# Query norms moved from the projected tiles to the attention scores, with one root computation for all rows

## What was changed

Query tiles are no longer rescaled. VectorE multiplies them with the rotary tables straight out of PSUM (`m1`, both halves of `m2`), GpSimd does all the sums, and ScalarE squares a tile in one instruction, whose sums by head VectorE takes. The sums of all 64 query tiles are kept (`ssq`, 256 per partition); at the start of the value tiles one root and four steps of 256 columns give 1/rms for all rows, and 16 small copies put them in the order of the attention units (`q_rstd`). There the pass for the maximum takes it as a scale for each row in place of 1.0, from a copy of 8 columns made once per batch. Key tiles are still rescaled, with the sums now on VectorE and all rotary sums on GpSimd.

```diff
--- before.py
+++ after.py
@@ -666,6 +666,9 @@
         y0 = sb("y0", [P, 4])
         vy = sb("vy", [P, 4])
         half_e = sb("half_e", [P, 4])
+
+        ssq = sb("ssq", [P, NT * GQ * 4])
+        rootq, y0q, vyq, rstdq = (squares[:, i, NT * GQ * 4 * n:NT * GQ * 4 * (n + 1)] for i in range(2) for n in range(2))
         rstd = sb("rstd", [P, 2, 4])
         rr = sb("rr", [P, 4, E])
         qvo = sb("qvo", [P, 2, 2 * E])
@@ -692,8 +695,8 @@
         ot_full, ot_done = sem("ot_full"), sem("ot_done")
         pj_full, pj_read = sem("pj_full"), sem("pj_read")
         eps_set, sq_done, root_done, rs_step = sem("eps_set"), sem("sq_done"), sem("root_done"), sem("rs_step")
-        m1_done, m2_done = sem("m1_done"), sem("m2_done")
-        rr_done = [sem(f"rr_done{i}") for i in range(2)]
+        m1_done, m2_done, rr_done = sem("m1_done"), sem("m2_done"), sem("rr_done")
+        ss_done, rootq_done, rsq_step = sem("ss_done"), sem("rootq_done"), sem("rsq_step")
         qt_full, qt_done = sem("qt_full"), sem("qt_done")
         nk_done, v_hi = sem("nk_done"), sem("v_hi")
         table_full, k0_full = sem("table_full"), sem("k0_full")
@@ -701,8 +704,9 @@
         qs_done = [sem(f"qs_done{i}") for i in range(2)]
         vs_done = [sem(f"vs_done{i}") for i in range(2)]
         LAG = 2
-        NQK = GQK * NT
+        NQ, NQK = GQ * NT, GQK * NT
         HT = NT // 2
+        HH = HD // 2
         four = lambda x: x.rearrange("p (h d) -> p h d", d=HD)
 
         def groups(eng, body):
@@ -812,6 +816,7 @@
                 for i in range(2):
                     sp.wait_ge(ks_done[i], 16 * GQ)
                     sp.wait_ge(qs_done[i], 16 * NQK // 2)
+                sp.wait_ge(rsq_step, 4 + 4 * BT)
                 pages = load_new_keys(sp, keep, table[0:1, 0:NPP], 0, keep["kg0"], k0_full)
                 for g in range(GQK + 1, GQK + GV):
                     group(g, "v", None, False, pages if g == GQK + 1 else [])
@@ -861,15 +866,17 @@
                         s = g * NT + t
                         if kind != "v":
                             a.wait_ge(pj_full, s + 1)
-                            ge(a, rs_step, 4 * s - 4)
-                            for h in range(4):
-                                sq = nc.scalar.activation(squares[:, t % 2, HD * h:HD * (h + 1)],
-                                                          pp[:, t % NP, HD * h:HD * (h + 1)], ACT.Square,
-                                                          scale=HD ** -0.5, accum_out=ss[:, t % 2, h:h + 1])
-                            sq.then_inc(sq_done, 1)
-                            a.wait_ge(sq_done, s + 1)
+                            ge(a, ss_done, s - 1)
+                            nc.scalar.activation(squares[:, t % 2, :], pp[:, t % NP, :], ACT.Square, scale=HD ** -0.5)\
+                                .then_inc(sq_done, 1)
+                        if kind == "k":
+                            a.wait_ge(ss_done, s + 1)
+                            ge(a, rs_step, 4 * (s - NQ) - 4)
                             nc.scalar.activation(root[:, t % 2, :], ss[:, t % 2, :], ACT.Sqrt, bias=eps[:, :])\
                                 .then_inc(root_done, 1)
+                        if kind == "v" and g == GQK and t == 0:
+                            a.wait_ge(ss_done, NQK)
+                            nc.scalar.activation(rootq, ssq[:, :], ACT.Sqrt, bias=eps[:, :]).then_inc(rootq_done, 1)
                         if kind == "q" and t % 2 == 1:
                             k_copy(g, t // 2)
                         if kind == "v":
@@ -909,9 +916,28 @@
                                                 table[at, :].rearrange("p (x n) -> p x n", n=BT)[:, :, n],
                                                 float(PSIZE), prowf[at, 0:1], ALU.mult, ALU.add).then_inc(at_done, 1)
 
+                def sum_squares(dst, i):
+                    nc.vector.tensor_reduce(dst, four(squares[:, i, :]), mybir.AxisListType.X, ALU.add).then_inc(ss_done, 1)
+
+                def q_roots():
+
+                    step = lambda ins, n: (ins.then_inc(rsq_step, 1), dve.wait_ge(rsq_step, n))
+                    dve.wait_ge(rootq_done, 1)
+                    step(nc.vector.reciprocal(y0q, rootq), 1)
+                    step(nc.vector.scalar_tensor_tensor(vyq, ssq[:, :], EPS, y0q, ALU.add, ALU.mult), 2)
+                    step(nc.vector.scalar_tensor_tensor(vyq, vyq, -0.5, y0q, ALU.mult, ALU.mult), 3)
+                    step(nc.vector.scalar_tensor_tensor(rstdq, vyq, 1.5, y0q, ALU.add, ALU.mult), 4)
+                    by_token = rstdq.rearrange("p (t g r) -> p t g r", g=GQ, r=4)
+                    by_head = keep["q_rstd"][:, :].rearrange("p (t b g) -> p t b g", b=BT, g=GQ)
+                    for b in range(BT):
+                        for r in range(4):
+                            nc.vector.tensor_copy(by_head[S * r:S * (r + 1), :, b, :],
+                                                  by_token[S * b:S * (b + 1), :, :, r]).then_inc(rsq_step, 1)
+
                 def body(g, kind):
                     if isinstance(g, int) and g == GQK:
                         v_rows()
+                        q_roots()
                     z = 0 if kind == "q" else 1
                     for t in range(NT):
                         s, i = g * NT + t, t % 2
@@ -919,40 +945,48 @@
                             dve.wait_ge(v_hi, s - GQK * NT + 1)
                             nc.vector.tensor_tensor(vo[:, i, 1, :], pp[:, t % NP, :], vo[:, i, 0, :].bitcast(F32),
                                                     ALU.subtract).then_inc(pj_read, 1)
+                        elif kind == "q":
+
+                            dve.wait_ge(sq_done, s + 1)
+                            ge(dve, rr_done, s - 1)
+                            nc.vector.tensor_tensor(four(m1[:, i, :]), four(pp[:, t % NP, :]),
+                                                    tabA[:, z, t, :].unsqueeze(1).to_broadcast([P, 4, HD]), ALU.mult)
+                            for at, of in ((0, HH), (HH, 0)):
+                                swapped = nc.vector.tensor_tensor(
+                                    four(m2[:, i, :])[:, :, at:at + HH], four(pp[:, t % NP, :])[:, :, of:of + HH],
+                                    tabB[:, z, t, at:at + HH].unsqueeze(1).to_broadcast([P, 4, HH]), ALU.mult)
+                            swapped.then_inc(pj_read, 1)
+                            sum_squares(ssq[:, :].rearrange("p (t g r) -> p t g r", g=GQ, r=4)[:, t, bass.ds(g, 1), :]
+                                        .rearrange("p o r -> p (o r)"), i)
                         else:
 
-
-                            dve.wait_ge(root_done, s + 1)
+                            sk = s - NQ
+                            dve.wait_ge(sq_done, s + 1)
+                            sum_squares(ss[:, i, :], i)
+                            dve.wait_ge(root_done, sk + 1)
                             nc.vector.reciprocal(y0[:, :], root[:, i, :]).then_inc(rs_step, 1)
-                            dve.wait_ge(rs_step, 4 * s + 1)
+                            dve.wait_ge(rs_step, 4 * sk + 1)
                             nc.vector.scalar_tensor_tensor(vy[:, :], ss[:, i, :], EPS, y0[:, :], ALU.add, ALU.mult)\
                                 .then_inc(rs_step, 1)
-                            dve.wait_ge(rs_step, 4 * s + 2)
+                            dve.wait_ge(rs_step, 4 * sk + 2)
                             nc.vector.scalar_tensor_tensor(half_e[:, :], vy[:, :], -0.5, y0[:, :], ALU.mult, ALU.mult)\
                                 .then_inc(rs_step, 1)
-                            dve.wait_ge(rs_step, 4 * s + 3)
+                            dve.wait_ge(rs_step, 4 * sk + 3)
                             nc.vector.scalar_tensor_tensor(rstd[:, i, :], half_e[:, :], 1.5, y0[:, :], ALU.add, ALU.mult)\
                                 .then_inc(rs_step, 1)
-                            dve.wait_ge(rs_step, 4 * s + 4)
-                            ge(dve, m2_done, 2 * s - 2)
+                            dve.wait_ge(rs_step, 4 * sk + 4)
+                            ge(dve, m2_done, 2 * sk - 2)
                             nc.vector.tensor_tensor(four(nn[:, i, :]), four(pp[:, t % NP, :]),
                                                     rstd[:, i, :].unsqueeze(2).to_broadcast([P, 4, HD]), ALU.mult)\
                                 .then_inc(pj_read, 1)
                         if t % 2 == 0 and more(g):
                             w_lo(g + 1, t // 2)
-                        if kind != "v":
+                        if kind == "k":
                             dve.wait_ge(pj_read, s + 1)
-                            if i == 1:
-                                ge(dve, rr_done[1], g * HT + t // 2)
+                            ge(dve, rr_done, s - 1)
                             nc.vector.tensor_tensor(four(m1[:, i, :]), four(nn[:, i, :]),
```

(41 more changed lines are left out.)

## The computation

```python
q = einsum('bsd,ed->bse', x, Wq).reshape(B, S, 32, 128)    # 32 query heads
k = ...  # 8 key heads;  v = ... # 8 value heads
rms = lambda t, w: t * rsqrt(mean(t*t, -1) + 1e-6) * w
q, k = rope(rms(q, q_norm_w), pos), rope(rms(k, k_norm_w), pos)
k_all, v_all = concat(k_cache[block_table], k), concat(v_cache[block_table], v)   # 512 + 32 keys
scores = einsum('bqhd,bkhd->bhqk', q, k_all) * 128 ** -0.5
scores = where(valid, scores, -1e30)
out = einsum('bhqk,bkhd->bqhd', softmax(scores), v_all) ... @ Wo.T
```

## Where the time went without the edit

| | us |
|---|---|
| median of 3 runs | 1675.43 |
| lowest, highest | 1674.02, 1676.36 |
| profiled execution, its own time | 1677.33 |
| profiled execution, span | 1675.3 |
| TensorE busy | 1575.6 (94%) |
| VectorE busy | 943.0 (56%) |
| ScalarE busy | 768.7 (46%) |
| GpSimd busy | 353.9 (21%) |

### One profiled run, no edit

The page is one execution under the profiler, slowest core; times in us unless marked ns, Lnnn a source line. Parts: engine busy times, 40 slices in busy tenths (PEclk is TensorE's granted clock), DMA queues, the critical chain, the costliest instruction groups (busy, mean ns, idle before and its releaser), DMA issues. The chain is left out here.

```text
span 1675.3 us, 29872 instructions
## 1 busy us (share of the span) xinstructions
PE 1575.6 (94%) x8798; PEld 1303.2 (78%) x8798; DVE 943.0 (56%) x2432; ACT 768.7 (46%) x2409; POOL 353.9 (21%) x413
## 2 busy tenths in 40 slices
PE   7799999898999999999799999999989999989999
PEld 6677776444777777888688898889879889878887
DVE  4211111512888888882576777677767767733334
ACT  2222110102655555663465666566656656633322
POOL 1100000000666655650211121112111111100000
PEclk9899999998999999999899999999999999989999
DMA  4300020102454546467888889788888888753331
GB/s 160 80 24 24 24 80 1 42 19 82 145 169 142 165 144 205 134 195 259 262 283 277 268 277 288 246 288 286 280 247 281 287 292 271 245 178 101 101 101 50
DMA packets 243557, 293.31 MB, mean 175 GB/s; under 512 B 29048, under 2 KB 184856, under 8 KB 243288
## 3 DMA queue, kind: packets, MB, share of 16 engines
q1 hardware_dynamic: 224296, 223.44, 42.8%
q0 software_dynamic: 18432, 67.12, 11.8%
q10 hardware_dynamic: 688, 1.07, 0.2%
HBM read 232.82 MB, written 58.72 MB: 174 GB/s over the span
## 5 line engine op out<-in xcount | busy, mean ns | idle before, releaser
L1320 PE MATMUL pS<-kg,qb 128*128 128x288 f32 (+1 forms) x1024 | 287.6, 404 | 27.1 <-DMA qb<-q_s 14.8
L1231 ACT ACTIVATE pr<-pr,nmax 128x544 f32<-128x544 f32 x256 | 192.0, 750 | 231.7 <-DVE nmax L1277 231.7
L1343 PEld LDWEIGHTS pO<-pT,vg 128*128 128x128 f32 x2048 | 270.8, 194 | 27.2 <-DMA vn<-v_s 14.2
L1343 PE MATMUL pO<-pT,vg 128*128 128x128 f32 x2048 | 274.7, 278 | 8.8 <-DMA vn<-v_s 8.7
L1277 DVE CUSTOM_DVE_ANT_0 pr<-pS,mask 128x544 f32<-128x544 f32 x256 | 185.6, 725 | 101.1 <-PE pS L1320 94.3
L1320 PEld LDWEIGHTS pS<-kg,qb 128*128 128x128 f32 x1024 | 178.2, 194 | 63.0 <-issue 19.0
L1045 PE MATMUL pp<-wTh_q,xh 128*128 (+1 forms) x384 | 160.9, 419 | 22.4 <-DVE kg L938 12.8
L976 POOL TENSOR_TENSOR kg<-kg,woT 128x256 f32<-128x256 f32 x160 | 151.4, 968 | 139.0 <-DVE kg L938 139.0
L1329 PE MATMUL pP<-ident,pr 128*128 128x128 f32 x1024 | 161.4, 281 | 0.0
L1047 PE MATMUL pp<-wTh_q,xl 128*128 (+1 forms) x384 | 151.3, 394 | 0.0
L1046 PE MATMUL pp<-wTl_q,xh 128*128 (+1 forms) x384 | 151.0, 393 | 0.0
(11 more groups left out here) (171 smaller groups left out, 2780.2 us busy)
## 6 DMA issues: line engine op xcount, KB each, us to landing
kg<-kc_s SPq DMA_DIRECT2D x512, 128.0 KB, 3.3
q_s<-qvo SPq DMA_DIRECT2D x64, 256.0 KB, 2.3
qb<-q_s SPq DMA_DIRECT2D x64, 256.0 KB, 6.3
o_s<-oo SPq DMA_DIRECT2D x32, 512.0 KB, 8.6
o_in<-o_s SPq DMA_DIRECT2D x16, 1024.0 KB, 6.8
vn<-v_s SPq DMA_DIRECT2D x192, 64.0 KB, 4.4
kn<-in_L_cond_k_cache_dram SPq DMA_DIRECT2D x16, 512.0 KB, 4.3
kc_s<-ko SPq DMA_DIRECT2D x16, 512.0 KB, 3.5
```

The lines of the kernel that those rows point to most:

```text
L1231: nc.scalar.activation(pr[:, k % 4, 0:NKEY], pr[:, k % 4, 0:NKEY], ACT.Exp, bias=nmax[:, i:i + 1], scale=-1.0, accum_out=total[:, i:i + 1] ...
L1320: mm = nc.tensor.matmul(pS_keys[:, keys], qb[h // HH][:, h % HH, :], kg[m % 2][:, first_page:end_page, h, :], start=True, stop=True)
L1343: nc.tensor.matmul(out, vg[m % 2][:, c, HD * h:HD * (h + 1)], pT[:, i, P * c:P * (c + 1)], start=(c == 0), stop=False)
```

## Timing with the edit

New time over old: 0.9843, so faster.

The kernel after the change takes 1647.74 us (median of 4 runs, 1646.1 to 1651.01) against 1674.72 us before (4 runs): 27.0 us less, ratio 0.9843 with a 95% interval of 0.9821 to 0.9865. The profiled executions have spans of 1644.7 and 1675.3 us.

The account below looks back on a forecast made before the run. The prediction took late release of PSUM to hold up TensorE in the query tiles, with TensorE setting the pace after the change. Terms -31 + 3 + 3 + 1 = -24 us gave 1651 us, range 1641 to 1664.

Parts of the forecast that it names:

- PSUM comes free late because the rescaling stands behind squares, root and steps: Projection stage, query tiles: TensorE waits for the rescaling behind four squares, a root and four tiny steps, 0.57 us a tile.
- Size of the gain: 64 query tiles: 0.57 us each, 36 us at most, taken as 31 us since some waits for weights stay.
- near 2.5 us per query tile: VectorE's load after the change, without tiny steps but with a reduction of about 0.7 us; TensorE then sets the pace.
- Key tiles: The 16 key tiles gain a reduction and a GpSimd sum each, perhaps 0.2 us a tile, 3 us given back.
- Roots for all rows: Start of the value stage: four 256-wide steps and 16 small copies, about 4 us, of which TensorE feels 3.
- Attention: Maximum pass gets a per-row scale, plus one small copy per batch; TensorE bounds there, so 0 to 1 us.
- The rival: Attention: per-row scale doubles the maximum pass, 0.2 us in each of 256 units, +50 us, about 1701; slower overall: chance 0.06.

## Looking back

### Why the forecast of 1651 us held, and which steps of it did not

**Main cause.** The change saves 27.0 us (1674.72 to 1647.74 us) because the 64 query tiles go from 271.1 to 233.0 us. Before, a query tile took 4.24 us although TensorE's own work takes 3.61 us, because VectorE's order was full: 3.74 us of instructions per tile (the groups of its lines over 61 tiles, 228.2 us in all, where the ends of neighbours overlap a little), 0.35 us of waiting ahead of the rotary sum, nearly all of it for GpSimd's product (21.2 us over 61, 19.8 of them for GpSimd), and the short gaps between. About 1 us of that was stretching while GpSimd worked: the four steps on 4 columns took 1.30 us in sum instead of 0.68 us, and the rotary multiplication m1 1.06 us instead of 0.69 us. Two changes of one part each show it. With the four small steps alone (reciprocal and refinement of 1/rms) left out of the kernel before, the query tiles took 234.0 us and the kernel 1634.56 us, against 1670.41 us of the kernel before beside it. With all the steps in place and only GpSimd's product cut to a thirty-second, they took 233.9 us and the kernel 1638.89 us, against 1671.89 us. In the changed kernel VectorE has 2.48 us of instructions per tile (148.7 us over 60).

**"PSUM comes free late because the rescaling stands behind squares, root and steps": half right, and this step failed in its cause.** TensorE did wait for the rescaling, and the four steps ahead of it did hold it up, but as work in VectorE's order. The four squares and the root did not set the pace, as ScalarE's part of the chain had slack: two more squares in each query tile, 0.5 us, lengthened 64 tiles by 3.3 us, where a chain that set the pace would have cost 32 us, and the kernel stayed the same (ratio 1.0016, 0.9994 to 1.0038). In the tile looked at, the root lay ready for 0.85 us while VectorE finished m1, and over 61 tiles of the kernel before VectorE waited 1.1 us in all for the root. What the prediction has wrong is which engine sets the pace: it was VectorE's full order, stretched by GpSimd. The prediction adds up VectorE's load only for the changed kernel. The number came out because the change removes VectorE's load as well as the chain.

**Size of the gain: forecast 31 us, at most 36; measured 38.1 us.** The floor was taken as 3.65 us from a value tile, the pace before as 4.22 us from two tiles, and 5 us were taken off for waits for weights that would stay. The query tiles reach 3.61 us, the mean before was 4.24 us (271.1 / 64), and no such waits are left: (4.24 - 3.61) x 64 = 40 us, less 2 us as the first tile after the change takes 5.7 us.

**VectorE "near 2.5 us per query tile": right.** 692 ns for m1, two halves of 415 ns, 677 ns for the reduction, 0.34 us for weights.

**Key tiles: forecast +3 us, measured +5.4 us.** A key tile keeps its rescaling and steps and gains a reduction of 676 ns ahead of the root. With the squares and their sums back on ScalarE for key tiles alone they took 62.9 us, no more than before, though GpSimd still did all their sums. So the term is the reduction, 0.34 us a tile of it felt, and GpSimd's sums cost no time there.

**Roots for all rows: forecast +3 us, measured +10.0 us.** This term was the most mis-sized. VectorE needed 6.9 us, not 4: 1.75 us for the reciprocal, 3 x 0.43 us for the other steps, 3.78 us for 16 copies. They stand with 3.2 us of row numbers in front of the first value tile's way out of PSUM, so TensorE waited 7.55 us instead of the 3 us allowed. Then it ran at a granted clock of 0.53, mostly the lower of its two levels (1.2 of 2.4 GHz), in the next 6 us, and that tile took 6.25 us instead of 3.65; the forecast has no term for this. The two tiles lost 7.4 and 2.6 us. With this work left out the value tiles took 51.6 us at the full clock and the kernel 1636.38 us, against 1670.41 us of the kernel before beside it. Nor did the roots have to be taken at once: with a root and four steps put back into each query tile, behind the release of PSUM, the query tiles stayed at 232.1 us.

**Attention: forecast 0 to +1 us.** The scale by row made the maximum pass 784 ns instead of 725 ns, and no loss shows in the stage: the pass still waits for scores (63.4 us in 820 to 1470 us). The stage took 678.7 us against 685.2 us, but this isn't shown to be a gain of the change. Over the traces of kernels with the old pass it took 678.3, 685.2, 690.6 and 691.7 us, with the new one 675.3, 678.7, 679.0 and 679.6 us; the ranges meet, and TensorE's waits for loads of queries and values (q_s, v_s) differ from one execution to the next. Whether some us of it belong to the change stays open; the changed kernel with a constant scale in the pass was not run. The rival, a pass twice as long that would cost 50 us, did not happen.

**The sum.** Forecast -31 + 3 + 3 + 1 = -24 us; the traces give -38.1 + 5.4 + 10.0 = -22.7 us for the projection stage. A gain 7 us too small and losses 9 us too small cancelled, which is luck. The medians moved by 27.0 us; the 4 us beyond the projection stage are not explained.

### What to carry to other kernels

When TensorE waits for a buffer, ask not only what stands in the chain to its release but how full the releasing engine's order is: its instructions, its waits, and what another engine adds to them. The busy share doesn't tell: from 420 to 678 us of the kernel before VectorE was busy for 218.5 of 258 us and TensorE for 238.2 us, and yet VectorE set the pace. A short instruction whose mean is far above its usual length (a step on 4 columns at 620 ns beside others at 162) points to a collision. Making the other side of it small gave as much here as leaving the steps out (query tiles 233.9 and 234.0 us). Work gathered from a loop into one place has to be put where its engine has room: here it stood in front of the first tile of the next stage and gave back a quarter of the gain.

### What the runs showed of the hardware

- VectorE instructions with two SBUF inputs were stretched while GpSimd worked on SBUF: in the kernel before m1 took 1059 ns on average instead of 691, and the last step 1.13 us instead of 0.16 where it stood beside GpSimd's sum. Those with one input in PSUM (the weights' pass, 680 ns) or with one input only (reduction 677 ns, small reciprocal 169 ns) were not stretched beside GpSimd. The Trainium skill, "SBUF — State Buffer", section "Who interferes with whom", says that a VectorE instruction with two SBUF inputs contends with a GpSimd instruction that reads SBUF, and that the later one waits until the first is through. The trace agrees for the step that ended at 608.56 with GpSimd's sum at 608.54. It agrees for m1 too, and there GpSimd pays as well: m1 starts at 605.34 and ends at 606.58, 0.55 us after the first of GpSimd's two products, and the second product takes 1.19 us against 0.73 us of the first and ends 0.60 us after m1. The two products one by one:

```profile
605.29 0.73 POOL L976 TENSOR_TENSOR kg<-kg,woT 128x256 f32<-128x256 f32 x1 [2.31 <-DVE kg L938]
...
605.99 1.19 POOL L976 TENSOR_TENSOR kg<-kg,woT 128x256 f32<-128x256 f32 x1
```

- In the changed kernel m1 reads the unnormalised tile out of PSUM, so it no longer has two SBUF inputs. Its 692 ns don't show by themselves that this is what helps, as in the two tiles looked at (599 to 606 us) GpSimd is idle while m1 runs.
- A reciprocal of 256 columns took 1753 ns, the steps of the same width behind it 430 ns. The Trainium skill, "VectorE: DVE Perf Modes", section "First, the fixed hardware budget", describes the reciprocal as an iterative division with repeats, which fits four times the length; no run here separates this from another cause. On 4 columns the reciprocal took 169 ns, no more than a step.
- Sixteen copies of 32x64 cost 3.78 us, 0.24 us each.
- The maximum pass with its scale from a tensor took 784 ns, with the constant 1.0 it took 725 ns.
